# Turning h and the attention output by DMA instead of on TensorE, with the DiGCN biases added by TensorE and a new order of work

## The edit

- The ReLU and the split of each h into a high and a low part are done on the untransposed tile in SBUF (ScalarE the high, VectorE the low part), and one DMA transpose turns both parts at once. The same is done for the attention output. TensorE's twelve transposes of h and of the output for each graph are gone; the adjacency and the second layer's exponentials are still transposed there.
- The DiGCN biases are no longer added by VectorE (left and right) and GpSimd (self). A bias stands in two rows (high and low) of a group of 32 partitions; the left, self and right biases stand in three such groups. Three matmuls over 32 rows each, 384 columns wide, start the sums in three PSUM banks. ScalarE, not VectorE, then copies the left and right values out of PSUM; the self value is copied as before.
- x is loaded a second time for the residual, and the adjacency a second time for the scores. The diagonal and the side masks of the adjacency have two buffers.
- Banks and the order of work in all engines are new, and the pipeline goes back five graphs instead of four, so it has one more step. TensorE's step is now: biases 0, graph scores 1, values 0 (right, left), probabilities times values, values 0 (self), transposed exponentials, weighted sums 0 and 1, q and k, graph scores 0, transposed adjacency, output projection, v, biases 1, head scores, values 1.

The core of the diff (the other engines' new orders are left out):

```diff
+        h_split = [sb(f"h_split{s}", [128, 2, D], F16) for s in range(3)]
+        hT = [sb(f"hT{s}", [128, 2, C, 128], F16) for s in range(3)]
+        hT_hi, hT_lo = [hT[s][:, 0] for s in range(3)], [hT[s][:, 1] for s in range(3)]
...
+            def load_x_again(g):
+
+                i = 2 * g.pair + g.parity
+                if g.back(2).begun():
+                    sp.wait_ge(res_step[0], g.back(2).done())
+                sp.dma_start(x_res[:, g.parity, :], x[bass.ds(i, 1), :, :].rearrange("a n d -> n (a d)")
+                             ).then_inc(x_res_loaded[g.parity], 16)
+
...
+            def turn_h(s, read_last, g):
+                ready = sp.to_reg(g.done()) if g.in_loop() else g.done()
+                if g.back(1).begun():
+                    read = sp.to_reg(g.back(1).done()) if g.in_loop() else g.back(1).done()
+                    sp.wait_ge(consts_made, 12)
+                    sp.wait_ge(read_last, read)
+                else:
+                    sp.wait_ge(consts_made, 12)
+                sp.wait_ge(hT_lo_made[s], ready)
+                sp.dma_start_transpose(hT[s][:, :, :, :].rearrange("p a c n -> p (a c) n"),
+                                       h_split[s][:, :, :].rearrange("p a d -> p (a d)")).then_inc(h_turned[s], 16)
+
...
+            for l in range(L):
+                for w in range(3):
+                    sp.dma_start(bias_rows[32 * w:32 * w + 1, l, :], b_digcn[l, w:w + 1, :]).then_inc(bias_in, 16)
...
+                g1, g2, g3, g4, g5 = t.back(1), t.back(2), t.back(3), t.back(4), t.back(5)
+                if g3.exists():
+                    load_x_again(g3)
                 if t.exists():
                     if not t.first():
                         load_x(t)
+                if g5.exists():
+                    turn_probs(2, g5)
+                if t.exists():
                     if not t.first():
                         load_adj(t)
-                if g3.exists():
-                    turn_probs(3, g3)
-                    turn_probs(1, g3)
-                    turn_probs(0, g3)
-                    turn_probs(2, g3)
-                if g4.exists():
-                    store(g4)
-
+                if g5.exists():
+                    turn_probs(0, g5)
+                    turn_probs(1, g5)
+                    turn_probs(3, g5)
+                if g3.exists():
+                    turn_h(2, v_done, g3)
+                if t.exists():
+                    turn_h(0, val_done[0][SELF], t)
+                if g5.exists():
+                    turn_o(g5)
+                if g3.exists():
+                    load_adj_again(g3)
+                if g1.exists():
+                    turn_h(1, u_done[1], g1)
+                if g5.exists():
+                    store(g5)
+
+            sp.wait_ge(bias_split, 1)
+            for w in range(3):
+                sp.dma_start(bias_hi[32 * w + 1:32 * w + 2, :, :], bias_lo[32 * w:32 * w + 1, :, :]).then_inc(bias_ready, 16)
...
-            def self_bias(l, g):
-                pool.wait_ge(self_copied[l], g.done())
-                if g.back(1).begun():
-                    pool.wait_ge(ctx_made[l], g.back(1).done())
-                pool.tensor_tensor(self_val[l][:, :], self_raw[l][:, :], bd[:, l, SELF, :],
-                                   ALU.add).then_inc(self_made[l], 1)
...
-            def hT_hi_of(s, g, last_read):
-
-                act.wait_ge(tr_done[s], g.done())
-                if g.back(1).begun():
-                    act.wait_ge(last_read, g.back(1).done())
-                act.activation(hT_hi[s][:, :, :], t_ps[s].rearrange("p (c n) -> p c n", c=C), ACT.Relu).then_inc(hT_hi_made[s], 1)
+            def h_hi_of(s, made, g):
+
+                act.wait_ge(made, g.done())
+                if g.back(1).begun():
+                    act.wait_ge(h_turned[s], g.back(1).turned())
+                act.activation(h_split[s][:, 0, :], h_nat[s][:, :], ACT.Relu).then_inc(hT_hi_made[s], 1)
...
+            def side_values(l, side, g):
+
+                w = (LEFT, RIGHT)[side]
+                act.wait_ge(val_done[l][w], g.done())
+                if g.back(1).begun():
+                    act.wait_ge(ctx_done[l], g.back(1).done())
+                act.activation(val[l][:, side, 0:D], val_ps[l][w][:, 0:D], ACT.Copy,
+                               scale=VAL_SCALE).then_inc(val_made[l][side], 1)
...
-            def hT_lo_of(s, g):
+            def h_lo_of(s, g):
 
                 dve.wait_ge(hT_hi_made[s], g.done())
-                dve.scalar_tensor_tensor(hT_lo[s][:, :, :], t_ps[s].rearrange("p (c n) -> p c n", c=C), 0.0,
-                                         hT_hi[s][:, :, :], ALU.max, ALU.subtract).then_inc(hT_lo_made[s], 1)
-
...
-
+                if g.back(1).begun():
+                    dve.wait_ge(h_turned[s], g.back(1).turned())
+                dve.scalar_tensor_tensor(h_split[s][:, 1, :], h_nat[s][:, :], 0.0, h_split[s][:, 0, :],
...
-            def transposes(s, made, g):
-
-                pe.wait_ge(made, g.done())
-                for c in range(C):
-                    ins = pe.transpose(t_ps[s][:, c * 128:(c + 1) * 128], h_nat[s][:, c * 128:(c + 1) * 128], ident[:, :])
-                ins.then_inc(tr_done[s], 1)
...
+            def value_biases(l, g):
+
+                if g.first():
+                    pe.wait_ge(bias_ready, 16 * 3)
+                for w in range(3):
+                    rows = slice(32 * w, 32 * (w + 1))
+                    pe.matmul(val_ps[l][w][:, 0:D], bias_one[rows, :], bias_hi[rows, l, :], start=True, stop=False)
+
             def node_values(l, w, g):
 
                 if g.first():
                     pe.wait_ge(w_split_lo, 3 * l + w + 1)
                 for c in range(C):
                     ins = three(val_ps[l][w][:, 0:D], hT_hi[l][:, c, :], hT_lo[l][:, c, :], wd_hi[:, l, w, c, :],
-                                wd_lo[:, l, w, c, :], c == 0, c == C - 1)
+                                wd_lo[:, l, w, c, :], False, c == C - 1)
                 ins.then_inc(val_done[l][w], 1)
...
-                if g1.exists():
-                    if g3.exists():
-                        pe.wait_ge(qk_lo_made[0], g3.done())
+                g1, g2, g3, g4, g5 = t.back(1), t.back(2), t.back(3), t.back(4), t.back(5)
+                if g1.exists():
+                    if g2.exists():
+                        pe.wait_ge(self_copied[1], g2.done())
+                    elif t.back(6).exists():
+                        pe.wait_ge(out_made, t.back(6).done())
+                    if g4.exists():
+                        pe.wait_ge(score_made[2], g4.done())
+                    elif g3.exists():
+                        pe.wait_ge(ctx_made[1], g3.done())
+                    elif t.back(6).exists():
+                        pe.wait_ge(o_step[2], t.back(6).done())
+                    elif g2.exists():
+                        pe.wait_ge(val_made[0][1], g2.done())
+                    if g4.exists():
+                        pe.wait_ge(v_made, g4.done())
                     else:
-                        pe.wait_ge(ctx_made[0], g1.done())
-                    transposes(1, shifted[0], g1)
-                if g3.exists():
-                    pe.wait_ge(hT_lo_made[2], g3.done())
+                        pe.wait_ge(exp_done[0], g1.done())
+                    value_biases(0, g1)
+                if g2.exists():
+                    pe.wait_ge(val_made[1][0], g2.done())
+                    graph_scores(1, g2)
+                if g1.exists():
+                    node_values(0, RIGHT, g1)
+                    node_values(0, LEFT, g1)
+                if g5.exists():
+                    if g1.exists():
+                        pe.wait_ge(val_made[0][1], g1.done())
+                    elif g4.exists():
+                        pe.wait_ge(score_made[2], g4.done())
+                    elif g3.exists():
+                        pe.wait_ge(ctx_made[1], g3.done())
+                    elif t.back(6).exists():
+                        pe.wait_ge(o_step[2], t.back(6).done())
+                    weigh_by_probs(g5)
+                if g1.exists():
+                    node_values(0, SELF, g1)
+                if g2.exists():
+                    if g4.exists():
+                        pe.wait_ge(score_made[0], g4.done())
+                    elif g3.exists():
+                        pe.wait_ge(sides_made[1], g3.done())
+                    transpose_exp(g2)
+                if g1.exists():
+                    if g2.exists():
+                        pe.wait_ge(exp_done[1], g2.done())
+                    weigh_values(0, g1)
...
```

More of the change, by code:

```diff
@@ L257, in two_gnn_blocks @@
         squares_made = [sem(f"squares_made{l}") for l in range(L)]
+        h_turned = [sem(f"h_turned{s}") for s in range(3)]
         hT_hi_made = [sem(f"hT_hi_made{s}") for s in range(3)]
@@ L299, in run_pipeline @@
                     step(Graph(pair, parity, B - 1))
-            for pair in range(last, last + 2):
```

(149 more changed lines are left out.)

500 lines of the change are left out of this document (181 added, 319 removed).

## What the kernel has to compute

```python
def layer(h, params):                                   # DiGCN, two layers
    u = jnp.einsum('bid,bjd->bij', h, h) / temper
    a = jax.nn.softmax(u, axis=-1)
    delta = a * adjacency_matrix
    attn = delta / (jnp.sum(delta, axis=-1, keepdims=True) + 1e-10)
    hl, hs, hr = h @ wl.T + b_l, h @ ws.T + b_s, h @ wr.T + b_r
    ctx = einsum(attn * upper, hl) + diag(attn)[..., None] * hs + einsum(attn * lower, hr)
    o = (ctx - mean) / jnp.sqrt(var + LN_EPS) * g + beta
    return (jax.nn.relu(o), None)
...
q, k, v = x @ Wq.T, x @ Wk.T, x @ Wv.T + bv              # attention, 12 heads of 32
a = softmax(q k^T * SCALE + encoding_bias)               # a row that is all zero gives zero
o = einsum(a, v)
return o @ Wo.T + bo
...
h = jnp.maximum(_layernorm(x, axis=-1), 0.0)
x = x + _L0_gnn_ref(h, adj, ...)
h = jnp.maximum(_layernorm(x, axis=-1), 0.0)
x = x + _L1_gnn_ref(h, adj, ...)
```

## The kernel as it stood

| | before |
|---|---|
| time, median of 3 (lowest to highest) | 3041.59 us (3039.66 to 3046.52) |
| profiled execution: time, span | 3024.52 us, 3022.8 us |
| TensorE matmul busy | 2824.5 us, 93% |
| TensorE weight load busy | 1967.8 us, 65% |
| VectorE busy | 2753.5 us, 91% |
| ScalarE busy | 1965.4 us, 65% |
| GpSimd busy | 1394.7 us, 46% |
| the DMA queue that SyncE issues to, share of 16 engines | 24.2% |

### One profiled run, no edit

One profiled execution on the slowest core, in us unless ns is written; L12 is line 12 of the kernel. 1 busy time (PEld: TensorE's weight loads), 2 busy tenths in 40 slices (PEclk: granted clock), 3 DMA queues, 4 the chain that ended last, 5 costly groups with the idle time before them and its releaser, 6 DMA issues. The chain is left out here.

```text
span 3022.8 us, 95931 instructions
## 1 busy us (share of the span) xinstructions
PE 2824.5 (93%) x30464; PEld 1967.8 (65%) x30464; DVE 2753.5 (91%) x10706; ACT 1965.4 (65%) x7307; POOL 1394.7 (46%) x1809
## 2 busy tenths in 40 slices
PE   0899999999999999999999999999999999999996
PEld 0566666666666666666666666666666666666664
DVE  7699999999999999999999999999999999999995
ACT  1366666666666666666666666666666666666665
POOL 0244444444444444444444444444454444444443
PEclk9999999999999999999999999999999999999997
DMA  3122222222222222222222222222222222222222
GB/s 117 19 55 53 57 56 52 57 56 52 60 53 52 60 53 54 58 53 55 59 53 53 60 52 53 60 50 55 60 53 54 58 53 54 58 53 55 57 53 53
DMA packets 471375, 168.12 MB, mean 56 GB/s; under 512 B 416816, under 2 KB 471344, under 8 KB 471344
## 3 DMA queue, kind: packets, MB, share of 16 engines
q1 hardware_dynamic: 470624, 167.73, 24.2%
q10 hardware_dynamic: 720, 0.01, 0.0%
HBM read 41.83 MB, written 25.17 MB: 22 GB/s over the span
## 5 line engine op out<-in xcount | busy, mean ns | idle before, releaser
L1070 PE MATMUL bank<-wd_hi,hT_hi 128*128 128x384 f16 x2304 | 753.4, 327 | 0.0
L1071 PE MATMUL bank<-wd_lo,hT_hi 128*128 128x384 f16 x2304 | 753.2, 327 | 0.0
L1072 PE MATMUL bank<-wd_hi,hT_lo 128*128 128x384 f16 x2304 | 753.0, 327 | 0.0
L538 ACT ACTIVATE score_junk<-score_neg 128x128 f32<-128x128 f32 x1536 | 452.7, 297 | 248.0 <-DVE top_neg L839 247.5
L528 ACT ACTIVATE prob<-score_neg,shifted_top 128x128 f32<-128x128 f32 x1536 | 499.5, 389 | 94.7 <-DVE shifted_top L780 94.7
L433 POOL TENSOR_TENSOR prob_hl<-prob,prob_hl 128x384 f16<-128x384 f32 x512 | 497.9, 973 | 118.4 <-ACT prob_hl L562 118.4
L398 POOL TENSOR_TENSOR rstd<-var,half_neg 128x1 f32<-128x1 f32 x512 | 312.8, 611 | 348.3 <-DVE var L796 267.3
L839 DVE CUSTOM_DVE_ANT_0 score_neg<-bank,adj_s,scl 128x128 f32<-128x128 f32 x1536 | 438.5, 346 | 1.2 <-issue 1.1
L1070 PE MATMUL bank<-hT_hi,wm_hi 128*128 128x128 f16 x2304 | 395.7, 220 | 2.5 <-DVE hT_lo L686 2.5
L1071 PE MATMUL bank<-hT_lo,wm_hi 128*128 128x128 f16 x2304 | 395.7, 220 | 0.0
L1072 PE MATMUL bank<-hT_hi,wm_lo 128*128 128x128 f16 x2304 | 395.6, 220 | 0.0
(11 more groups left out here) (155 smaller groups left out, 7650.7 us busy)
## 6 DMA issues: line engine op xcount, KB each, us to landing
x_in<-in_x SPq DMA_DIRECT2D x128, 192.0 KB, 2.4
out<-out_sb SPq DMA_DIRECT2D x128, 192.0 KB, 1.9
adj_in<-in_adj SPq DMA_DIRECT2D x128, 64.0 KB, 1.8
pT<-prob_hl SPq DMA_TRANSPOSE x512, 2.7
wd_raw<-in_w_digcn SPq DMA_DIRECT2D x6, 576.0 KB, 7.9
wm_raw<-in_w_mha SPq DMA_DIRECT2D x4, 576.0 KB, 11.0
bd<-in_b_digcn SPq DMA_DIRECT2D x6, 192.0 KB, 8.5
lnw<-in_ln_w SPq DMA_DIRECT2D x2, 192.0 KB, 8.1
```

The costliest lines, as they stand in the source:

```text
L538: ins = act.activation(score_junk[:, r, c, :], score_neg[:, r, c, :], ACT.Copy, accum_out=score_sum[:, r, c:c + 1])
L1070: pe.matmul(out_ap, a_hi, b_hi, start=first, stop=False)
L1071: pe.matmul(out_ap, a_hi, b_lo, start=False, stop=False)
L1072: return pe.matmul(out_ap, a_lo, b_hi, start=False, stop=last)
```

## Expected

TensorE was taken to bound the kernel at 22.7 us a graph; 1.5 us saved a graph is 192 us over 128 graphs, with 15 us for fill and drain: 3042 - 192 + 15 = 2865 us, range 2800 to 2965 us.

## On the chip

Faster: a run takes 8.2% less time than it did.

| | before | after |
|---|---|---|
| time, median of 4 (lowest to highest) | 3040.62 us (3036.41 to 3046.52) | 2792.07 us (2791.28 to 2793.20) |
| span of the profiled execution | 3022.8 us | 2789.6 us |
| TensorE matmul busy | 2824.5 us, 93% | 2667.2 us, 96% |
| VectorE busy | 2753.5 us, 91% | 2348.0 us, 84% |
| ScalarE busy | 1965.4 us, 65% | 2083.4 us, 75% |

The ratio is 0.9182, with a 95% interval of 0.9166 to 0.9198: 248.6 us less. The profiled executions lie 233.2 us apart; the other executions of the kernel before took 12 to 22 us more than its profiled one (3024.52 us).

A forecast was written before the change was run, and what follows sets the result against it.

The forecast's parts named there:

- the engine that sets the pace: Whole kernel: TensorE bounds it, busy 969 us of the middle 1000 us at the full clock, 22.7 us a graph.
- The removed transposes: TensorE: four groups of three transposes removed, each holding it 0.36 us, together 1.4 us a graph.
- the term of the waits: TensorE ahead of the transposes of h: idle 0.7 us a graph; a graph 1.8 us shorter if gone, 1.1 if moved elsewhere.
- The bias matmuls: TensorE: two added groups, three row groups of 384 columns each, about 0.17 us a group, 0.33 us for both.
- Filling and draining: Start and end of the kernel: the added pipeline step and the DMA trips cost some 15 us.
- VectorE was forecast at 18.9 us: VectorE: loses four additions of 0.545 us, 2.2 us a graph, and falls to about 18.9 us, below TensorE's 21.2 us.
- ScalarE was forecast at 17.5 us: ScalarE: takes the four copies, from 15.3 to about 17.5 us a graph, below TensorE's 21.2 us.
- The danger that turned tiles come late to TensorE: Four turned tiles a graph: 0.5 us more wait at each gives about 3170 us; chance of slower by over 0.2%: 0.10.

## Afterwards

### Why the prediction was right or wrong

The forecast was 2865 us, with 2800 to 2965 us as the range; the time is 2792.07 us. The direction and the engine that sets the pace were right, the size was too small, and the range missed the time by 8 us.

The main cause of the gain: TensorE sets the pace, and it lost 1.28 us of transposes and about 1.1 us of waits a graph, against some 0.5 us of added bias matmuls. A graph fell from 22.67 to 20.75 us, 1.92 us, or 246 us over 128 graphs; 13 us come back at start and end. Of the 73 us between forecast and time, 54 us are the 0.42 us a graph by which 1.92 us exceeds the forecast 1.5 us; some 15 us more are there because the forecast read the graph's time from the profiled execution of the kernel before and took it off the median, while the other executions took 12 to 22 us more than the profiled one. Term by term:

- The removed transposes were taken as 1.4 us a graph, from the distance of their starts. With twelve transposes put back into the changed kernel as extra work, a graph took 22.03 instead of 20.75 us, and the kernel 2956.93 us: 1.28 us. The term was good within 0.12 us, and that run shows that TensorE has no slack.
- The step that failed is the term of the waits. The forecast put TensorE's waits ahead of the h transposes at 0.7 us a graph, set a saving of 1.8 us for all of them gone and 1.1 us for as long ones coming back elsewhere, and chose 1.5 us between the two. None came back: in the middle 1000 us TensorE's recorded idle time fell from 31 us to none. With 1.8 us the forecast would have been 2827 us, still 35 us too high, as the waits were worth more than 0.7 us.
- The waits were undersized because 0.7 us a graph is the recorded idle time. By the runs all waits that went were worth 22.67 - 22.03 = 0.64 us, the part of the gain that stays when twelve transposes are put back, plus the 0.50 us by which a graph is shorter without the bias matmuls: 1.1 us. One place accounts for 0.77 us of it: ahead of the third h's transposes, once a graph, the starts lay 0.93 us apart on average instead of 0.16 us, where the recorded idle time was 0.61 us. The record counts a matmul as busy for 0.33 us though the next could start after 0.16 us, so each wait is shown 0.16 us too short: one that is given as 0.23 us had its starts 0.39 us further apart than they need be. The Trainium skill (Perfetto Trace Analysis, section Identifying the Most-Contended Engine) says that the share of time in which matmuls are busy is not a good measure of how close TensorE is to its roofline, because matmuls are pipelined. This trace agrees: in the middle of the kernel before, 3% of the time was recorded as idle, and the waits were worth 1.1 of 22.67 us, 5%.
- The bias matmuls were taken as 0.33 us, by columns. Without them the kernel took 2736.28 us, 56 us less, 0.44 us a graph (0.50 us in the middle). The three row groups do run at once, as forecast: three matmuls last 0.34 us together. What was missing is about 0.1 us at the change from 128-row to 32-row matmuls and about as much at the change back, around the first layer's biases; the second layer's stand ahead of the head scores, where that change is made anyway.
- Filling and draining cost 13 us by the spans of the profiled executions, where 15 us were forecast.
- VectorE was forecast at 18.9 us and came to 17.9 us a graph; ScalarE was forecast at 17.5 us and came to 16.2 us. On VectorE, besides the bias additions, some instructions with inputs in SBUF ran faster: the masked diagonal took 282 instead of 630 ns, since no GpSimd instruction stands beside it any more. In the kernel before, 125 of the 256 started during a GpSimd instruction of 128x384 and took 1.00 us instead of 0.27 us, and each of the 45 waits ahead of the third h in the middle 1000 us came right behind one of these. The Trainium skill states the sharing (GPSIMD Engine Reference, section 1, Specifications): GpSimd's SBUF interfaces are shared with VectorE, and VectorE instructions with two SBUF inputs contend with it. The traces agree: the masked diagonal, with both inputs in SBUF, is the one that goes from 0.27 to 1.00 us.
- The danger that turned tiles come late to TensorE was named in the forecast, which put the time in that case at 3170 us. It is real and much larger than put, but not in this order. With only the turning moved to DMA in the old order, the kernel took 4909.91 us, and 4591.32 us with a better queue order; TensorE waited 12.4 us a graph for turned tiles in the first, and its mean granted clock fell to 0.83, so matmuls of 384 columns started 0.32 us apart in part of each graph, at 1.2 GHz, instead of 0.16 us at 2.4 GHz. In the changed kernel it waited for no turned tile in the middle stretch: the third h's turn is issued at 1504.31 us, lands about 2.7 us later, and q begins at 1508.11 us, after the DiGCN weighted sums.
- Could the new order have been enough without VectorE's relief? With 1.5 us of VectorE work a graph added to the changed kernel it took 2796.80 us, 5 us more, and 20.75 us a graph as without it, so about half of the relief (3.2 us) was not needed. Without any of it VectorE's 21.1 us would be more than the 20.75 us that a graph now takes; this is worked out, not run. And with the transposes merely dropped from the old order the kernel took 3099.64 us, slower than before, since the low part of h, read from SBUF, took 1.10 instead of 0.55 us on VectorE beside GpSimd. How much of the 1.1 us of waits went through the order and how much through the shorter VectorE instructions was not run. An estimate from the trace of the kernel before: the waits ahead of the third h cost 0.39 and 1.03 us in turn; had the masked diagonal taken 0.27 instead of 1.00 us, the h would have come 0.73 us earlier, and nothing and 0.30 us would be left, which is 0.56 us a graph, half of the 1.1 us.

### What to carry to other kernels

Removed work on the engine that sets the pace is worth its full time only if the others can follow: compute each one's time a graph after the change against the new period, and look at which of its instructions will stand beside which of GpSimd's. Turning by DMA takes TensorE time away but adds some 4 us of latency to a tile (0.5 us for the high part, 0.55 us for the low part, 2.7 us for the DMA), so it has to come with an order that puts other work on TensorE there. Measure a wait on TensorE by the distance of starts, not by the recorded idle time.

### What the runs showed of the hardware

- VectorE instructions with two SBUF inputs wait for a long GpSimd instruction that runs when they start: the masked diagonal took 0.27 to 0.28 us alone and 1.00 us beside a GpSimd instruction of 128x384, and ended 0.15 us behind it each time. The low part of h took 0.55 us with an input in PSUM, whatever GpSimd did, and 0.56 us from SBUF in the changed kernel, where no such instruction runs when it starts. With the transposes dropped from the old order it took 1.10 us on average, up to 1.35 us, and the long ones ended 0.41 to 0.42 us behind GpSimd's. Neither a GpSimd instruction on one element a partition (118 of the 384 low parts in the changed kernel start during one and take 0.56 us) nor one that starts later slowed them (the low part of the attention output in the changed kernel: 0.55 us in 123 such cases). Moving an operand from PSUM to SBUF can thus make an instruction slower.
- Matmuls of three row groups into three banks ran at once (0.34 us for three of 384 columns), and changing to them from matmuls over 128 rows cost about 0.1 us (starts 0.26 instead of 0.16 us apart), and changing back about as much (0.27 us).
- Eight DMA transposes a graph instead of four, with the DMA share at 0.51 instead of 0.24, left the time of one at 2.7 to 2.8 us.
